# Values of two stretches in one run, six places for exponentials, and factors loaded last

**Profiler page.** The page is one execution under the profiler, slowest core; times in us unless marked ns, Lnnn a source line. Parts: engine busy times, 40 slices in busy tenths (PEclk is TensorE's granted clock), DMA queues, the critical chain, the costliest instruction groups (busy, mean ns, idle before and its releaser), DMA issues.

```text
span 612.8 us, 16752 instructions; the slowest of 8 cores (607.5 to 612.8 us)
## 1 busy us (share of the span) xinstructions
PE 532.2 (87%) x6144; PEld 244.1 (40%) x6144; DVE 475.3 (78%) x840; ACT 370.3 (60%) x508; POOL 36.1 (6%) x44
## 2 busy tenths in 40 slices
PE   1747987979989898999989998889999999999987
PEld 1312333434344344344434444343444444444443
DVE  5417898999999999776777677858788888878682
ACT  2610653557756677675766766747777777777220
POOL 5000000000000000000000020010111110111120
PEclk9985998999999999997999999979999999999999
DMA  8999303100012001002000019773566566656755
GB/s 185 164 203 215 61 2 104 36 2 1 3 41 66 2 3 35 3 2 71 1 3 1 2 18 154 149 132 104 136 141 140 123 139 156 139 128 151 172 103 172
DMA packets 20655, 53.03 MB, mean 87 GB/s; under 512 B 1760, under 2 KB 8928, under 8 KB 20576
## 3 DMA queue, kind: packets, MB, share of 16 engines
q0 software_dynamic: 11888, 25.17, 26.0%
q1 hardware_dynamic: 8688, 26.79, 13.5%
HBM read 51.95 MB, written 8.39 MB: 98 GB/s over the span
## 4 chain that ended last, share of the span: by engine, by line
PE 57%; DVE 14%; DMA 10%; issue 10%; ACT 7%; DVEq 0%; ACTq 0%; SPq 0%; POOL 0%; POOLq 0%
PE gp L991 11%; PE pv L1079 10%; PE stP L1055 9%; PE gp L1031 8%; PE gp L1041 7%; PE gp L1001 5%; ACT PT L931 5%; PE pr L1085 4%; DMA Wq<-wq 4%; DMA Wo<-wo 3%; DMA xrot<-x 3%; DVE PT L798 3%; DVE attnT L815 2%; PE gp L979 1%; DVE stat L660 1%
## 5 line engine op out<-in xcount | busy, mean ns | idle before, releaser
L931 ACT ACTIVATE PT<-stP,negc 128x1024 bf16<-128x1024 f32 (+1 forms) x320 | 301.4, 983 | 141.3 <-PE stP L1057 141.0
L798 DVE TENSOR_TENSOR PT<-PT,decay 128x1024 bf16<-128x1024 bf16 (+1 forms) x320 | 192.0, 606 | 49.2 <-ACT PT L931 47.2
L1079 PE MATMUL pv<-PT,V 128*32 128x256 bf16 (+3 forms) x2560 | 108.3, 262 | 4.7 <-DVE PT L798 3.9
L1055 PE MATMUL stP<-QT,KT 64*128 64x512 bf16 (+1 forms) x320 | 91.0, 354 | 8.5 <-ACT PT L931 8.2
L1057 PE MATMUL stP<-QT,KT 64*128 64x512 bf16 (+1 forms) x320 | 91.4, 355 | 0.0
L1085 PE MATMUL pr<-PT,ones 128*32 128x256 bf16 (+3 forms) x1280 | 84.2, 260 | 0.0
L1001 PE MATMUL gp<-Wv,xnT 128*128 128x512 bf16 x256 | 69.5, 404 | 15.2 <-DVE V L705 8.4
L1079 PEld LDWEIGHTS pv<-PT,V 128*32 128x32 bf16 x2560 | 53.0, 96 | 66.5 <-issue 63.2
L991 PE MATMUL gp<-xnT,Wk 128*128 128x512 bf16 x256 | 67.2, 395 | 4.4 <-DVE xnT L696 1.9
L991 PE MATMUL gp<-xnT,Wq 128*128 128x512 bf16 x256 | 63.8, 380 | 6.1 <-DVE KT L710 4.7
L1031 PE MATMUL gp<-Wo,attnT 128*128 128x512 bf16 x256 | 62.4, 380 | 5.5 <-DVE x L727 2.6
(11 more groups left out here) (67 smaller groups left out, 452.4 us busy)
## 6 DMA issues: line engine op xcount, KB each, us to landing
xrot<-x SPq DMA_DIRECT2D x24, 512.0 KB, 4.8
x<-bfn POOLq DMA_DIRECT2D x16, 512.0 KB, 5.8
out<-outb SPq DMA_DIRECT2D x16, 512.0 KB, 4.0
xrot<-bo POOLq DMA_DIRECT2D x12, 512.0 KB, 5.7
xfirst<-x SPq DMA_DIRECT2D x4, 512.0 KB, 7.1
Wk<-wk POOLq DMA_DIRECT2D x2, 1024.0 KB, 25.8
Wq<-wq POOLq DMA_DIRECT2D x2, 1024.0 KB, 36.1
Wv<-wv POOLq DMA_DIRECT2D x2, 1024.0 KB, 41.7
```

Of the source, the lines that this page charges most:

```text
L798: v.tensor_mul(pt, pt, decay[:, off + no:off + 512].unsqueeze(1).to_broadcast([128, 2, 512 - no])).then_inc(s_pm, 1)
L931: a.activation(p_tile(g, no), st_tile(g, no), AF.Exp, bias=negc[:, c * 8 + p % 2 * 4 + p // 2:][:, 0:1]).then_inc(s_exp, 1)
L1055: t.matmul(stP[g % 2][:, no:512], KT[0:64, ks:ks + 128], QT[0:64, qs + no:qs + 512], start=True, stop=True, tile_position=(0, 0))
L1079: t.matmul(pv[x:x + 32, half * 256 + no // 2:(half + 1) * 256], V[:, vo + h * 64 + half * 32:vo + h * 64 + half * 32 + 32], p_part(g, h, a ...
```

**Timings so far.**

- time, median of 3 runs: 615.36 us (615.26 to 615.51)
- profiled execution, its own time: 614.41 us
- span of the profiled core (slowest of 8): 612.8 us
- spans of the 8 cores: 607.5 to 612.8 us
- mean granted TensorE clock of the cores: 0.968 to 0.980
- TensorE matmul busy: 532.2 us (87%)
- VectorE busy: 475.3 us (78%)
- ScalarE busy: 370.3 us (60%)
- chain that ended last, by engine: PE 57%, DVE 14%, DMA 10%, issue 10%, ACT 7%
- exponentials (line 931): 320, 983 ns each
- decay products (line 798): 320, 606 ns each
- TensorE waiting for VectorE's squares (line 1012): 10.0 us in 2 waits, longest 9.0
- TensorE waiting for exponentials (line 1055): 8.2 us in 15 waits, longest 0.8
- g2s loaded, issue to landing: 15.6 us

**Task.**

```python
scores = einsum('bhnd,bhmd->bhnm', Q, K) / sqrt(dk)
decay = where(delta > 0, -0.25 * log(max(delta, 1)), 0.0)   # delta = i - j; -inf for j > i
attn = softmax(scores + decay, axis=-1)
x = x + (attn @ V) @ Wo + bo          # Q, K, V = layernorm(x) @ W + b
W_real = einsum('abcd,cefg->abefdg', G1_R, G2_R).reshape(512, 512)   # W_imag alike
x_real, x_imag = split(layernorm(x), 2, axis=-1)
out = concat([x_real @ W_real.T - x_imag @ W_imag.T + b_r,
              x_real @ W_imag.T + x_imag @ W_real.T + b_i], -1)
x = x + out
```

**Patch.** The filling's course now counts the passes of scores and values too (`own`). Norm fillings (N, B) that are ready are put into a stretch one at a time while another filling is under way. The values of four steps are done together, in every second stretch. PT has six places in place of four. The selectors (512 columns) shrink to 4 columns that are broadcast when loaded as weights, and the temporary of the factor steps moves under V's last tile. The factors are loaded after the sixth tile of x, and the assumed arrival times in the ordering simulation are new.

```diff
--- before.py
+++ after.py
@@ -20,6 +20,7 @@
 NCH = SEQ // 512
 DEC_W = 2432
 QR = 8
+PR = 6
 
 
 
@@ -132,8 +133,13 @@
     for lab, by in fill:
         acc += COST[lab[0]]
         need[by] = max(need[by], acc)
+
+    width = [1 - trim(c, mt) / 512 for c, p, mt in STEPS]
+    own = [sum(width[2 * j:2 * j + 2]) + (1.5 * sum(width[2 * j - 4:2 * j]) if j % 2 == 0 and j else 0.0) for j in range(n)]
+    past = 0.0
     for j in range(1, n + 1):
-        need[j] = max(need[j], need[j - 1])
+        past += own[j - 1]
+        need[j] = max(need[j] + past, need[j - 1])
 
     time = [0.0]
     for j in range(n):
@@ -160,9 +166,10 @@
 
     for j in range(n):
         part = []
+        acc += own[j]
         while lab or queue:
             if lab is None:
-                lab, k = choose(j), 0
+                lab, k, beside = choose(j), 0, 0
                 if lab is None:
                     break
                 queue.remove(lab)
@@ -176,13 +183,15 @@
             acc, k = acc + w, k + 1
             if k == PASSES[lab[0]]:
                 ended[lab], lab = j, None
-        for x in [x for x in queue if x[0] in "NB" and ready(x, j)]:
-
+        for x in [x for x in queue if x[0] in "NB" and ready(x, j)][:1 - beside if lab else None]:
+
+            beside = 1
             queue.remove(x)
             part.append((x, 0, PASSES[x[0]]))
             acc, ended[x] = acc + COST[x[0]], j
-        stretch([2 * j, 2 * j + 1], part, prev)
-        prev = [2 * j, 2 * j + 1]
+
+        stretch([2 * j, 2 * j + 1], part, prev if j % 2 == 0 else [])
+        prev = (prev if j % 2 else []) + [2 * j, 2 * j + 1]
 
 
     stretch(fill=whole([("F", 11, 0)]), av=prev)
@@ -257,13 +266,15 @@
                     more = [("dma", "bf", n), n >= 2 and ("dma", "out", n - 2)]
                 elif what == "V" and n == 4 and lab[2] == 0:
                     more = [("M", 3)]
+                elif what == "V" and n == NT - 1 and lab[2] == 0:
+                    more = [("WR", 7)]
                 elif what == "B" and n:
                     more = [("BN", n - 1, lab[2])]
                 us = {"B": 0.3, "T": 0.65}.get(what, 0.67) + (0.4 if what == "T" and on_act(lab) else 0.0)
                 task("act" if on_act(lab) else "dve", ("E", lab), us, ("D", lab), *more)
     for g, (c, p, mt) in enumerate(STEPS):
         w = 1024 - 2 * trim(c, mt)
-        task("act", ("X", g), 0.19 + 0.00088 * w, ("S", g), g and ("X", g - 1), g >= 4 and ("V", g - 4),
+        task("act", ("X", g), 0.19 + 0.00088 * w, ("S", g), g and ("X", g - 1), g >= PR and ("V", g - PR),
              mt == 0 and p % 4 == 0 and ("BN", c, p // 4))
         task("dve", ("P", g), 0.03 + 0.00063 * w, ("X", g), ("P", g - 1) if g else ("M", 3))
     for n, g in last.items():
@@ -277,7 +288,7 @@
         task("act", ("R", n), 0.6, ("S2", n), n and ("R", n - 1))
         task("dve", ("A", n), 0.75, ("R", n), n and ("A", n - 1), n >= 2 and ("D", ("T", n - 2)))
         if n < NT:
-            task("dma", ("dma", "x", n), 7.5 + 1.4 * n if n < 4 else (34.0, 36.0, 44.0)[n - 4] if n < 7 else 5.0, n >= 7 and ("A", n - 3))
+            task("dma", ("dma", "x", n), 7.5 + 1.4 * n if n < 4 else (37.0, 39.0, 46.0)[n - 4] if n < 7 else 5.0, n >= 7 and ("A", n - 3))
             task("dma", ("dma", "bo", n), 10.0, ("E", ("O", n - 4, 1)) if n >= 4 else ("A", NT - 1))
             task("dma", ("dma", "bf", n), 6.0, ("A", NT + n))
             task("dma", ("dma", "out", n), 4.0, ("E", ("F", n, 1)))
@@ -298,10 +309,10 @@
     task("act", ("M", 3), 2.4, ("M", 2))
     task("dve", ("QB",), 0.1, ("A", 3))
     for i in range(56):
-        task("dve", ("W", i), 0.6, ("W", i - 1) if i else ("dma", "g"), i >= 7 and i % 7 == 0 and ("WR", i // 7 - 1))
+        task("dve", ("W", i), 0.6, ("W", i - 1) if i else ("dma", "g"), i >= 7 and i % 7 == 0 and ("WR", i // 7 - 1), i == 0 and ("M", 2))
         if i % 7 == 6:
             task("act", ("WR", i // 7), 1.4, ("W", i))
-    for name, us in (("wka", 20.0), ("wqa", 27.0), ("wva", 39.0), ("wkb", 47.0), ("wqb", 54.0), ("wvb", 61.0), ("g", 33.0)):
+    for name, us in (("wka", 18.5), ("wqa", 26.0), ("wva", 35.0), ("wkb", 43.0), ("wqb", 50.0), ("wvb", 58.0), ("g", 58.0)):
         task("dma", ("dma", name), us)
 
 
@@ -402,7 +413,7 @@
     dwk = nc.dram_tensor("wk", [D, D], F32, kind="ExternalInput").ap()
     dwv = nc.dram_tensor("wv", [D, D], F32, kind="ExternalInput").ap()
     dwo = nc.dram_tensor("wo", [D, D], F32, kind="ExternalInput").ap()
-    dcols = nc.dram_tensor("cols", [128, 528], F32, kind="ExternalInput").ap()
+    dcols = nc.dram_tensor("cols", [128, 20], F32, kind="ExternalInput").ap()
     dbv = nc.dram_tensor("bv", [1, D], F32, kind="ExternalInput").ap()
     dbo = nc.dram_tensor("bo", [1, D], F32, kind="ExternalInput").ap()
     dbf = nc.dram_tensor("bfn", [1, D], F32, kind="ExternalInput").ap()
@@ -424,7 +435,7 @@
         s_xb = [sem(f"res_plus_bo{j}") for j in range(4)]
         s_fb = [sem(f"x2_plus_bf{j}") for j in range(4)]
         s_w = {n: sem(n) for n in ("wk_a", "wk_b", "wq_a", "wq_b", "wv_a", "wv_b", "wo_in")}
-        s_ident, s_cols, s_sel, s_g = sem("ident_in"), sem("cols_in"), sem("selectors_in"), sem("g_in")
+        s_ident, s_cols, s_g = sem("ident_in"), sem("cols_in"), sem("g_in")
         s_bv = [sem("bv_in_a"), sem("bv_in_b")]
         s_out = [sem("out_slot0"), sem("out_slot1")]
 
@@ -460,16 +471,15 @@
         Wf, _ = place("Wf", FT * D, BF16)
         QT, _ = place("QT", QR * 512, BF16)
         xnT, at_xnT = place("xnT", FT * 512, BF16)
-        PT, _ = place("PT", 4 * 1024, BF16)
+        PT, _ = place("PT", PR * 1024, BF16)
         xrot, _ = place("xrot", 3 * 1024, F32)
         xnrot, _ = place("xnrot", 2 * 1024, BF16)
         recip, _ = place("recip", 256, F32)
-        wtmp, _ = place("wtmp", 512, F32)
         decay, _ = place("decay", DEC_W, BF16)
         ident, _ = place("ident_s", 160, BF16)
         ones32, _ = place("ones32", 32, BF16)
         cst, _ = place("cst", 4, F32)
-        cols, _ = place("cols_s", 528, F32)
+        cols, _ = place("cols_s", 20, F32)
         bq8, _ = place("bq8_s", 8, F32)
         bvB, _ = place("bvB", 1024, F32)
         stat, _ = place("stat", 4 * 16, F32)
@@ -482,6 +492,7 @@
 
         B1, _ = place("B1", DEC_W, F32, at=at_v + 32768 - 8 * DEC_W)
         B2, _ = place("B2", DEC_W, F32, at=at_v + 32768 - 4 * DEC_W)
+        wtmp, _ = place("wtmp", 512, F32, at=at_v + 32768 - 2048)
         xfirst, _ = place("xfirst", 4 * 1024, F32, at=at_attn)
         g1s, _ = place("g1s", 4 * 256, F32, at=at_attn + 16384)
         g2s, _ = place("g2s", 4 * 128, F32, at=at_attn + 16384 + 4096)
@@ -530,12 +541,12 @@
             return ((c * PAIRS + p) % QR) * 512
 
         def p_tile(g, no):
-            o = (g % 4) * 1024
+            o = (g % PR) * 1024
             return PT[:, o:o + 1024].rearrange("p (h n) -> p h n", h=2)[:, :, no:512]
 
         def p_part(g, h, a, no):
 
-            o = (g % 4) * 1024 + h * 512
+            o = (g % PR) * 1024 + h * 512
             return PT[:, o:o + 512].rearrange("p (m a q) -> p a m q", a=2, q=64)[:, a, no // 128:4]
 
         def st_tile(g, no):
@@ -559,21 +570,20 @@
             s.dma_start(out=ident[:, :], in_=dident).then_inc(s_ident, 16)
             load_x(2)
             load_x(3)
-            s.dma_start(out=cols[:, 0:16], in_=dcols[:, 0:16]).then_inc(s_cols, 16)
+            s.dma_start(out=cols[:, :], in_=dcols).then_inc(s_cols, 16)
 
             s.wait_ge(s_w["wk_a"], 16)
             load_bv(0)
-            s.dma_start(out=cols[:, 16:528], in_=dcols[:, 16:528]).then_inc(s_sel, 16)
             s.wait_ge(s_w["wq_a"], 16)
-            s.dma_start(out=g1s[:, :].rearrange("p (t n) -> p t n", t=4),
-                        in_=dg1.rearrange("(t p) n -> p t n", p=128)).then_inc(s_g, 16)
-            s.dma_start(out=g2s[:, :].rearrange("p (t n) -> p t n", t=4),
-                        in_=dg2.rearrange("(t p) n -> p t n", p=128)).then_inc(s_g, 16)
             load_x(4)
             load_x(5)
             s.wait_ge(s_w["wv_a"], 16)
             load_x(6)
             load_bv(1)
+            s.dma_start(out=g1s[:, :].rearrange("p (t n) -> p t n", t=4),
+                        in_=dg1.rearrange("(t p) n -> p t n", p=128)).then_inc(s_g, 16)
+            s.dma_start(out=g2s[:, :].rearrange("p (t n) -> p t n", t=4),
+                        in_=dg2.rearrange("(t p) n -> p t n", p=128)).then_inc(s_g, 16)
             for n in range(7, NT):
 
                 s.wait_ge(s_xn, n - 2)
@@ -699,6 +709,9 @@
                     t, half = lab[1], lab[2]
                     if t == 0:
                         v.wait_ge(s_bv[half], 16)
+                    if t == NT - 1 and half == 0:
+
+                        v.wait_ge(s_wfr, 16)
                     if t == 4 and half == 0:
 
                         v.wait_ge(s_mdec, 1)
@@ -744,6 +757,8 @@
                 tmp3 = wtmp[:, :].rearrange("p (b e) -> p b e", b=32)
                 if n == 0:
```

(17 more changed lines are left out.)

**After the run.** Faster: a run takes 1.2% less time than it did.

The changed kernel took 607.67 us (median of 4 runs, 606.24 to 608.56) beside 615.31 us for the one before (614.28 to 615.51). The ratio is 0.9883, 95% interval 0.9866 to 0.9899: 7.2 us less by the ratio. The forecast was 603.5 us with a range of 597 to 611. In this document medians are over all executions of a kernel, a few of which fell into a slower state of the chip; ratios, and differences worked out from them, leave those out.

What follows compares the result with a forecast made beforehand. TensorE bounds attention, VectorE close behind; arrivals and VectorE's order bound the start. 615.4 less 6 (start) and 5 (turns) gives 604.4, the clock perhaps 1 more: 603.5 us, range 597 to 611.

Steps and rivals of the forecast that it cites:

- The start: Before first scores: late factors and 1.0 MB less ahead of wv_a end the 9.01 us wait for squares; 6 us kept.
- 1 more for the clock: At the start: shorter idleness holds up TensorE's clock, which may give 1 us more, to 603.5.
- the next limit: At the start: once squares no longer stand, the values' weights become the limit, arriving some 5 us sooner.
- The turns: In attention: one of six turns per two stretches goes, 0.10 us each, eighty pairs make 8 us, 5 counted.
- The course and the six places: In attention: sharing out filling and six places for exponentials remove waits that were already short; zero by itself.
- The way to slower: From 65 to 200 us: factor steps meet full VectorE, bunched evictions cost 0.1 us in most stretches; 619 us, slower 0.08.

Runs made afterwards that it cites:

- the start part alone: Kernel before with factors loaded after the sixth tile of x, small selectors and new assumed arrival times, nothing else changed: 619.31 us, ratio 1.0055.

**Why the prediction was right in direction and range, and wrong in its terms.**

The kernel took 607.67 us, 7.2 us less than before, where 11.9 us less was forecast (603.5 us; the sum gives 603.4), and lies within the range. The gain has two causes of about equal size.

The first is the start. With the factors loaded at their old place and the rest of the change kept, the kernel took 611.6 us, 3.8 us more than the whole change. The second is the course by which filling is shared out to stretches, now that it counts the passes of scores and values. Read by when exponentials start, 4.2 us of the gain arise in the last chunk of queries. With values of two steps put back into every stretch, and the course counting them, 3.9 us arise there; with the start part alone none do. So it is the new sharing of the filling that wins there (the course with its rule for norm fillings) and not the saved turns, though up to 1.3 us of it may be clock. And the rest of the change depends on the course: with everything in place but the old course the kernel took 618.86 us beside 615.8 for the one before (ratio 1.0049, against 0.9883 for the whole change). That is 10.2 us, more than the whole gain. It is what the course is worth beside values in runs of four; put into the kernel before by itself it was never run.

The parts don't add up. The start part alone made the kernel 3.4 us slower, and the rest of the change on top of it was worth 10.6 us. With 48 of the 56 factor steps left out, the start part alone took 608.25 us and the whole change 607.16, and the rest is worth only 1.3 us, inside the intervals. So part of what the rest does is to take away what late factor steps cost.

**The start: 6 us forecast, 1 more for the clock; 3.8 us measured.** I said that VectorE stood at the first factor step, whose inputs were late, and held up the squares that TensorE needed. That was right: in the kernel before VectorE stood 10.87 us at this step, and with the factors loaded early in the otherwise changed kernel TensorE stood 10.36 us for squares, and with them late not at all. What failed is what I took as the next limit. I had the values' first weights some 5 us sooner, for 1.0 MB less ahead of them, and then as the limit. They landed at 35.3 us before and at 36.6 after, no sooner, and were no limit: TensorE began on them at 37.59, and the first exponential came 15.8 us earlier. The next limit was the second half of the query weights. It landed at 60.2 us before and at 58.9 after, so TensorE stood 9.64 us for it, and at exponential 8 only 5.2 us were left. The trace of the kernel before has this landing, so it could have been read there. The matmuls behind that wait ran at 1.2 GHz (8 in 3.57 us, later 1.89). The Trainium skill ("TensorE: Matmul & The Clock Gate", HAM oscillation) tells of a kernel in which the wait for a transfer lets the clock fall, so that the next matmuls start at the low clock; the trace agrees. What the clock by itself gave, no run here shows.

**The turns: 0.10 us each over 80 pairs, 8 us, of which 5 counted; 2.2 us measured** (putting values of two steps back into every stretch, the course counting them, took 611.59 us, ratio 0.9919 against 0.9883; the intervals touch). The price of one turn reads the same before and after: 0.21 us from the last sums to the scores, of which I put 0.11 down to the sums themselves, an estimate from their 256 columns at full clock; inside the value products a group of sums is followed by the next products after 0.11 us too. The Trainium skill ("TensorEngine Tiling (Array Packing)", Key Properties) says that a change of tiling mode drains the engine. The gap of 0.10 us at the change from 128x32 to 64x128 tiles fits it, though no run here tells a drain from another cause. What failed is the step from the price to the end. In the last chunk, where VectorE isn't full, the 32 turns saved show 0.3 us. TensorE isn't alone on the path: with two steps in every stretch it waited 3.8 us for exponentials and 7.9 us for VectorE to clear the values' tiles, with runs of four 9.8 and 12.0 us. So 10.1 us of waiting stand against the 8 saved. By exponential 96 the kernel with runs of four was even 4.0 us behind. It made this good mainly because it doesn't have the wait of 4.0 us in one piece for an attention output that stands behind the factor steps, and it waits 3.2 us less for decay products. VectorE being nearly full, which was my reason to take 5 for 8, was thus part of it, but taken too small, and ScalarE was left out.

**The course and the six places: zero.** This was the main miss. For the places it holds: four in place of six, with values in every stretch, gave 610.7 us beside 611.59 (ratios 0.9929 and 0.9919). For the course it is wrong twice over. I reckoned its worth from the waits of the kernel before, 8.2 us for exponentials in 15 waits, and called them short; what it had to be measured against were the waits that runs of four would make without it. With the old course the plan gives 7 passes of filling both to a stretch with values of four steps and to one with none. A stretch with none then lasted 2.16 us from its scores to the next ones on TensorE, and ScalarE's two exponentials alone take 2.12 us and can only begin once the first scores are done. So TensorE waited 16.5 us in 46 waits. The new course gives such stretches 10 passes and the others 4, and the waits are 9.8 us in 18. In the last chunk, where 9.8 of the 10.2 us arise, these waits are 8.5 us with the old course and 3.8 with the new one, so they account for 4.7 us there, and the clock lost for up to 2.3 more; the rest I can't split. And even with values of two steps everywhere, a kernel with the counting course was 7.8 us faster than the start part alone. Part of that may be the rule for norm fillings or the order on VectorE; I didn't part them.

**The way to slower: factor steps in the stretch where VectorE is full.** It was named and given too little chance. The start part alone was slower than the kernel before, 619.31 us, ratio 1.0055. Leaving out 48 of the 56 factor steps saved 11.3 us in it, and 2.4 us in the kernel before, or about 5 if its worse start isn't counted. The mechanism wasn't only a loss spread over most stretches, as I had it, but in good part one deadline: 6.1 of the 11.3 us lie between exponentials 96 and 128. There the attention output of the third chunk's first pair, which is written over the factors, stands behind the last factor step, and TensorE waited 2.78 us for it in one piece. In the whole change the same cut saves just 2.0 us, and no such wait is left. With values in every stretch and the rest of the change the wait was there, 4.0 us.

That the total fell within the range is in part luck, for errors of opposite sign met in it: the turns and the start were put too high, the course at nothing.

**What to carry to other kernels.**

When work is moved to every second slot, what fills the gaps has to be shared out anew by what each slot now holds, and that sharing can decide whether the move gains at all: compare each slot's work on the engine that issues it with what the engine beside it needs in the same time. A change that lets a late transfer stop blocking may only move the wait to the next arrival, as here from 9.01 us to 9.64, so read when the transfers behind it land. Background work pushed out of an idle start can run into its own deadline, here the place where its buffer is used again; look for that place before counting the start as won. And a part that is slower by itself, as the start part was here by 3.4 us, can still be worth its share in the whole.

**What the runs showed of the hardware that I had not expected.**

Part of the gain may be the clock. In the last chunk the kernel before had a drop to 1.2 GHz near 400 us on five of its eight cores; the kernel after on three, and for a shorter time. Windows from 400 to 450 us of the profiled core, before and then after; the third number from the right is PEclk, 0.93 and 1.00:

```profile
400.00:450.00 50.00, 45.26 (x565) 20.92 (x567) 36.55 (x64) 33.87 (x44) 5.02 (x6) 0.93 0.54 116
```

```profile
400.00:450.00 50.00, 45.19 (x585) 22.97 (x592) 39.50 (x68) 36.58 (x46) 4.68 (x6) 1.00 0.57 135
```

Counting lost clock as (1 - granted) times its duration, the mean of the 8 cores from exponential 192 to 319 is 1.9 us before, 0.6 after, 2.9 with the old course and 0 with values in every stretch. So up to 1.3 us of the last chunk's gain, and up to 2.3 us of what the old course costs there, may be clock and not the waits themselves. What brings the drop on is left open.
